# Two attention layers in split fp32: output products gathered ahead of PV, first and last steps reordered, identity transposes on TensorE

## The chip, the cores and the metric

The kernel runs on one core of a Trainium2 chip. The metric is the device time of one execution in microseconds; the kernel before takes 1301.23 us (median of three runs, 1300.67 to 1302.61). Engines: PE is TensorE (PEld its weight loads), DVE VectorE, ACT ScalarE, POOL GpSimd, SP the engine that issues most DMAs. Within an engine the instructions run in the order of its program.

## The reference

16 sequences of 64 tokens (1024 tokens) with 512 features go through two layers. Each layer adds to x a cross attention on its layer norm, then a feed-forward part on the layer norm of that.

```python
x = x + L0_xattn(layernorm(x), ctx)      # 32 query heads, 8 key/value heads of 128, biases, no mask
x = x + L0_ffn(layernorm(x))             # base product plus 8 experts of rank 16, gated
x = x + L1_xattn(layernorm(x), ctx)      # the same heads, rotary positions, mask, no biases
x = x + L1_ffn(layernorm(x))             # 4 streams mixed by a 4x4 matrix made by 50 Sinkhorn iterations
# attention, per key/value head g with its four query heads:
q, k, v = z @ Wq + bq, ctx @ Wk + bk, ctx @ Wv + bv
o = softmax(q k^T / sqrt(128)) v;  x += concat(o) @ Wo + bo
```

## The kernel before, in words

Every fp32 product is made of three products of rounded fp32 parts: a tensor is split in hi (rounded) and lo (the rest), and hi x hi, hi x lo and lo x hi are summed in PSUM (`split_product`, lines 377 to 384; its three matmuls have the lines 381, 382 and 383). With an inner size of 512 such a product is 12 matmuls of 512 columns. ScalarE writes the hi parts (it rounds while it copies), and VectorE or GpSimd subtracts for the lo parts: for weights `split_hi` (L721) and `split_lo` (L966), for the normalised input `norm_hi` (L708) and `norm_lo` (L1126), for the attention output L798 and `o_low` (L1192).

An attention layer runs over 8 groups (a key/value head with its four query heads) and two halves of 512 tokens (h = 0, 1): 16 steps s = 2g + h. Groups 1 to 6 are a hardware loop; group 0 and group 7 are written out, `first` marks step 0 and `last` step 15. `make_scores` (L460) multiplies the keys with the queries of this step, and ScalarE copies the result to SBUF (L755); `turn_scores` (L470) transposes it back so that VectorE can take maxima and sums; ScalarE exponentiates (L759), GpSimd normalises (L1004). In the meantime TensorE makes the queries and keys of the next step (`project_qk`: four query products and one key product). Then it turns the probabilities (L506) and the values (L511), makes the output products of the step before (`project_out`, four tiles of 128 tokens: x gets Wo times o), and multiplies probabilities and values (PV, L539): two halves d = 0, 1 of 12 matmuls each, 64 rows deep, which ScalarE and VectorE take out as o_hi and o_lo. VectorE adds the output products to x (`add_out`, L1147). In layer 0 ScalarE takes queries and keys out of PSUM with their biases (`copy_qk`); in layer 1 VectorE multiplies them with cos and sin (`turn_qk`, L1137 to L1139) and GpSimd adds the two terms (`turn_add`, L990).

The order in a step of the loop is: scores, value product, turning the scores, four query products and the key product, turning probabilities and values, output products 0 and 1, PV half 0, output products 2 and 3, PV half 1. In step 15 the output products 0 and 1 take the place of the query and key products. PSUM has eight banks: two of scores, and six of a ring of which `bank(s, j)` gives number (15 (s mod 2) + j) mod 6.

The order is written out by hand on each engine; engines wait for each other by counting semaphores. DMAs go through SP's queue in order. Weights for the next group are loaded once their lo parts exist.

The start of layer 0: `first_projections` (L549) makes the first key and value product from the context, as its four chunks arrive; the layer norm of the first half (`norm_nat`) is turned by TensorE (`norm_turn`, L397), split, and multiplied with Wq, whose parts ScalarE splits (L716) after z_hi. The second half's norm is turned in two pieces behind the third and fourth query product. The mask comes in by way of the buffer of the probabilities, and VectorE makes it to a byte mask (L1234) before the first scores may be stored there. The rotary tables for layer 1 are gathered by eight indirect DMAs (L1049), turned by TensorE in step 0 (`turn_tables`, L439) and copied by ScalarE to cos and sin (L739). The bias row of Wo is loaded in the buffer of raw Wo (`bias_rows`, L212), and GpSimd adds it to x (`add_bias`, L983).

## Time and profile before

| | us |
|---|---|
| median of 3 runs | 1301.23 (1300.67 to 1302.61) |
| the profiled execution | 1299.3 |
| its span | 1297.5 |
| TensorE busy | 1193.2 |
| VectorE busy | 751.0 |
| ScalarE busy | 434.6 |
| GpSimd busy | 407.6 |

The mean granted clock of TensorE is 0.970 of full speed over the span. A busy time is the sum of an engine's instructions without overlap. Of the span's last part (behind the second layer's attention) the Sinkhorn iterations on VectorE take most. In a timeline a row is one instruction or several alike in a row; the start is that of the first.

### The profile page before, as it was taken

What the parts mean: (1) busy time and instruction counts of PE and PEld (TensorE: products, weight loads), DVE (VectorE), ACT (ScalarE), POOL (GpSimd) and SP (SyncE); (2) the same over time, 40 slices, a digit from 0 to 9 for tenths busy, and PEclk for the clock granted to TensorE, in tenths of its full rate; (3) what the DMA queues carried; (4) which work ended last, traced back from release to release, by engine and by line L of the source; (5) the groups of instructions that cost most, each with busy time, mean ns of one, the idle gap of its engine ahead of it and who ended that gap; (6) DMA issues with size and microseconds to landing.
All of it is one profiled execution on the core that took longest, in us unless ns stands there. A gap on an engine that the chain in (4) does not pass through costs nothing.

```text
span 1297.5 us, 17537 instructions
## 1 busy us (share of the span) xinstructions
PE 1193.2 (92%) x6248; PEld 944.9 (73%) x6248; DVE 751.0 (58%) x1820; ACT 434.6 (33%) x760; POOL 407.6 (31%) x255
## 2 busy tenths in 40 slices
PE   6899999999999999999999999999999999996404
PEld 5778888888887888777777888888888888875201
DVE  6333333333333333476886666666666667678999
ACT  4543333333323343423232323232313232246304
POOL 4532222130313131340472525252535353220002
PEclk9999999999999999999999999999999999998757
DMA  6320202020202020010220202011010200000001
GB/s 203 114 81 1 81 0 81 0 73 8 73 8 73 8 73 1 10 57 1 82 73 9 73 9 72 8 44 37 15 65 0 81 0 35 1 3 1 0 0 65
DMA packets 45236, 52.56 MB, mean 41 GB/s; under 512 B 7568, under 2 KB 24592, under 8 KB 45200
## 3 DMA queue, kind: packets, MB, share of 16 engines
q1 hardware_dynamic: 44240, 51.02, 11.8%
q0 software_dynamic: 384, 1.05, 0.3%
q8 instruction: 21, 0.34, 0.1%
q14 instruction: 15, 0.12, 0.0%
q10 hardware_dynamic: 576, 0.02, 0.0%
HBM read 49.99 MB, written 2.10 MB: 40 GB/s over the span
## 4 chain that ended last, share of the span: by engine, by line
PE 83%; DVE 12%; ACT 2%; issue 1%; POOL 1%; DMA 0%; DVEq 0%; SPq 0%; ACTq 0%
PE ring L381 23%; PE ring L383 22%; PE ring L382 22%; PE ring L539 4%; PE scores L460 4%; DVE rot L1409 2%; DVE rot L1405 2%; PE scores L506 2%; PE scores L470 2%; DVE rot L1407 2%; PE ring L511 1%; POOL wo_lo L966 1%; PE scores L397 1%; DMA rot<-in_ctx_t 0%; DVE ring L1450 0%
## 5 line engine op out<-in xcount | busy, mean ns | idle before, releaser
L381 PE MATMUL ring<-wo_hi,o_hi 128*128 128x512 f32 x512 | 207.1, 405 | 3.1 <-POOL wo_lo L966 3.0
L381 PE MATMUL ring<-z_hi,wq_hi 128*128 128x512 f32 x512 | 203.5, 398 | 2.8 <-POOL wq_lo L975 2.8
L382 PE MATMUL ring<-wo_lo,o_hi 128*128 128x512 f32 x512 | 200.4, 391 | 0.0
L383 PE MATMUL ring<-z_hi,wq_lo 128*128 128x512 f32 x512 | 200.2, 391 | 0.0
L382 PE MATMUL ring<-z_lo,wq_hi 128*128 128x512 f32 x512 | 199.9, 390 | 0.0
L383 PE MATMUL ring<-wo_hi,o_lo 128*128 128x512 f32 x512 | 199.9, 390 | 0.0
L1147 DVE TENSOR_TENSOR x<-ring,x 128x512 f32<-128x512 f32 x128 | 88.4, 691 | 162.2 <-PE ring L383 162.1
L1004 POOL TENSOR_TENSOR probs<-probs,row_inv_sb 128x512 f32<-128x512 f32 x64 | 65.5, 1044 | 332.9 <-DVE row_inv_sb L1177 332.9
L798 ACT ACTIVATE o_hi<-ring 128x512 fp32r<-128x512 f32 x128 | 71.1, 597 | 272.0 <-PE ring L539 272.0
L1186 DVE TENSOR_TENSOR probs_t_lo<-scores,probs_t_hi 128x512 fp32r<-128x512 f32 x64 | 41.2, 686 | 172.7 <-ACT probs_t_hi L777 172.1
L1192 DVE TENSOR_TENSOR o_lo<-ring,o_hi 128x512 fp32r<-128x512 f32 x128 | 83.8, 687 | 79.5 <-ACT o_hi L798 79.3
L381 PEld LDWEIGHTS ring<-wo_hi,o_hi 128*128 128x128 f32 x512 | 96.1, 188 | 26.7 <-issue 3.4
L381 PEld LDWEIGHTS ring<-z_hi,wq_hi 128*128 128x128 f32 x512 | 96.5, 188 | 22.2 <-DVE z_lo L1126 3.0
L383 PEld LDWEIGHTS ring<-wo_hi,o_lo 128*128 128x128 f32 x512 | 96.1, 188 | 21.6
L383 PEld LDWEIGHTS ring<-z_hi,wq_lo 128*128 128x128 f32 x512 | 96.5, 188 | 20.8
L382 PEld LDWEIGHTS ring<-z_lo,wq_hi 128*128 128x128 f32 x512 | 96.7, 189 | 19.6 <-issue 0.2
L966 POOL TENSOR_TENSOR wo_lo<-wo_raw,wo_hi 128x2048 fp32r<-128x2048 f32 x16 | 73.5, 4597 | 117.1 <-ACT wo_hi L721 117.1
L382 PEld LDWEIGHTS ring<-wo_lo,o_hi 128*128 128x128 f32 x512 | 96.3, 188 | 18.1
L966 POOL TENSOR_TENSOR wq_lo<-wq_raw,wq_hi 128x2048 fp32r<-128x2048 f32 x15 | 69.1, 4610 | 90.4 <-ACT wq_hi L721 90.4
L990 POOL TENSOR_TENSOR q<-rot 128x512 f32<-128x512 f32 x64 | 82.5, 1289 | 45.9 <-DVE rot L1139 45.7
L759 ACT ACTIVATE probs<-probs 128x512 f32<-128x512 f32 x64 | 39.4, 633 | 147.0 <-DVE probs L1167 147.0
L777 ACT ACTIVATE probs_t_hi<-scores 128x512 fp32r<-128x512 f32 x64 | 34.7, 595 | 153.3 <-PE scores L506 153.3
(257 smaller groups left out, 2124.8 us busy)
## 6 DMA issues: line engine op xcount, KB each, us to landing
wq_raw<-in_wq SPq DMA_DIRECT2D x16, 1024.0 KB, 7.1
wo_raw<-in_wo SPq DMA_DIRECT2D x16, 1024.0 KB, 5.3
wk_raw<-in_wkv SPq DMA_DIRECT2D x8, 256.0 KB, 5.9
wv_raw<-in_wkv SPq DMA_DIRECT2D x8, 256.0 KB, 2.7
wk_raw<-in_wk SPq DMA_DIRECT2D x8, 256.0 KB, 7.3
wv_raw<-in_wv SPq DMA_DIRECT2D x8, 256.0 KB, 2.8
out_x<-x SPq DMA_DIRECT2D x8, 256.0 KB, 2.2
rot<-in_ctx_t SPq DMA_DIRECT2D x4, 256.0 KB, 6.0
```

Source lines behind the costliest of these rows:

```text
L381: pe.matmul(dst, hi_a[c], hi_b[c], start=(c == 0), stop=False)
L382: pe.matmul(dst, hi_a[c], lo_b[c], start=False, stop=False)
L383: last = pe.matmul(dst, lo_a[c], hi_b[c], start=False, stop=stop and c == n - 1)
L460: mm = pe.matmul(scores[S * odd:S * odd + S, d, (b % 2) * GH * S:(b % 2 + 1) * GH * S], k[:, seq * S:seq * S + S], q_by_seq[:, seq].rearra ...
L539: mm = pe.matmul(bank(h, 11 + 2 * d + odd)[:, cols], v[rows, b, :], probs_t[rows, b, :], start=start, stop=stop)
L798: act.activation(o_view(o_hi, b // 2, b % 2), pv_bank(h, b // 2, b % 2), ACT.Copy)\
L966: pool.tensor_tensor(lo[:], raw[:], hi[:], ALU.subtract).then_inc(done, 1)
L990: pool.tensor_tensor(q_by_seq[:, :, i, :] if i < GH else by_seq(k[:]), by_seq(rot[:, b, :]), by_seq(rot[:, 2 + b, :]), ALU.add)\
L1004: pool.tensor_tensor(probs[:, hp], probs[:, hp], row_inv_sb[:, hp, :].unsqueeze(2).broadcast_to([P, HB, S]), ALU.mult)\
L1147: dve.tensor_tensor(x[:, tile, :], bank(1 - h_prev, 7 + i), x[:, tile, :], ALU.add).then_inc(a["o_added"], 1)
L1186: dve.tensor_tensor(turned_heads(probs_t_lo, hp), scores[:, hp, :].rearrange("p (b n) -> p b n", n=P), turned_heads(probs_t_hi, hp), ALU.s ...
L1192: dve.tensor_tensor(o_view(o_lo, b // 2, b % 2), pv_bank(h, b // 2, b % 2), o_view(o_hi, b // 2, b % 2), ALU.subtract).then_inc(a["o_split ...
```

## The change

- **Loop steps.** All four output products come before PV; the two PV halves follow each other. VectorE does the four additions before the four o_lo.
- **Step 0.** The values are turned right behind the scores, the probabilities before the last product of `project_qk` (in layer 0 the last query product, in layer 1 the key product). In layer 0 the key product for the second half moves between making and turning the scores, and the scores wait for six instead of eight split tiles, since the tiles 2 and 3 of the second half's norm are turned in two ring banks; both tables are turned together before PV, ScalarE copies cos and VectorE sin. In layer 1 VectorE's rotation of the key goes behind the lo parts of the probabilities.
- **Last group.** wo_hi is split ahead of the four o_hi, behind a wait for the step's output products, instead of behind the third o_hi.
- **Start.** Wq is split before z_hi. The bias row has a buffer of its own, SP's wait for the bias additions is gone, and four of the eight additions move behind the first normalised probabilities.
- **Identity transposes.** TensorE turns the identity 20 times ahead of the first product and 4 times ahead of each of the next three context products, into a bank of the scores that is written anew later.

```diff
@@ -47,7 +47,7 @@
-FOUR_BANKS = {0: (0, 1), 7: (3, 4)}
+FOUR_BANKS = {0: (0, 1), 1: (2, 3), 7: (3, 4)}
...
+        bo_row = sb("bo_row", [P, D])
...
-        bias_rows = (wo_raw[:, 0, :], probs_flat[:, 0:D])
+        bias_rows = (bo_row[:], probs_flat[:, 0:D])
...
@@ -328,7 +336,6 @@ (sync)
-            sp.wait_ge(bias_added, TILES)
             load_wo(0, 0)
...
@@ -392,12 +399,15 @@ (tensor, norm_turn)
+                    if m == 1 and t == 2:
+                        pe.wait_ge(att[0]["qk_read"], 1)
+                        pe.wait_ge(att[0]["vt_out"], 1)
...
@@ -413,10 +423,14 @@ (project_qk)
+                    if before_last is not None and not keys and i == GH - 1:
+                        before_last()
                     split_product(dst_of(1 + i), ...).then_inc(a["qk_ready"], 1)
-                if prologue and layer_of(a):
-                    norm_turn(5, (0, 1))
+                if not keys:
+                    return
+                if before_last is not None:
+                    before_last()
...
@@ -450,7 +464,7 @@ (make_scores)
-                        pe.wait_ge(z_split, HT * (4 * layer_of(a) + 2))
+                        pe.wait_ge(z_split, HT * (4 * layer_of(a) + 2) - (2 if tables_too else 0))
...
@@ -476,21 +490,42 @@ (step)
                 elif not layer_of(a):
-                    pe.wait_ge(tables_out, 4)
+                    pe.wait_ge(sin_out, 2)
...
                 if first:
                     make_scores()
-                    if not layer_of(a):
-                        pe.wait_ge(ctx_lo_done, KC + 2)
-                        pe.wait_ge(a["vt_out"], 1)
+                if tables_too:
+                    pe.wait_ge(ctx_lo_done, KC + 2)
+                    split_product(bank(0, 1 + GH), chunks(wk_hi), chunks(wk_lo),
+                                  chunks(ctx_hi, half(1)), chunks(ctx_lo, half(1))).then_inc(a["qk_ready"], 1)
                 turn_scores()
+                if first:
+                    turn_values()
+                if tables_too:
+                    pe.wait_ge(z_split, HT * 2)
...
                     project_qk(a, 1 - h, lambda j: bank(h, j), new_set=(n + 1 if h else None),
-                               previous=(None if first else s * 4 - 4))
+                               previous=(None if first else s * 4 - 4), keys=not tables_too,
+                               before_last=(turn_probs if first else None))
+                if not first:
+                    turn_probs()
+                if not first:
+                    turn_values()
...
-                if last:
-                    project_out(a, lambda j: bank(h, j), (2,))
                 if not last:
                     pe.wait_ge(a["qk_read"], s * 5 + 10)
+                if not first:
+                    project_out(a, lambda j: bank(h, j), (2,) if last else (2, 3))
                 if tables_too:
                     turn_tables(0)
+                    turn_tables(1)
...
-                    if d == 0 and not first:
-                        project_out(a, lambda j: bank(h, j), (3,) if last else (2, 3))
+                    if d == 0 and last:
+                        project_out(a, lambda j: bank(h, j), (3,))
                     if d == 0 and tables_too:
-                        turn_tables(1)
-                        pe.wait_ge(tables_out, 2)
+                        pe.wait_ge(cos_out, 2)
...
@@ (first_projections)
+                def keep_warm(count):
+                    for _ in range(count):
+                        pe.transpose(scores[:, 0, 0:P], ident[:], ident[:])
+
+                keep_warm(20)
                 for dst, hi, lo, hi_done, lo_done in pairs:
                     pe.wait_ge(hi_done, 1)
                     for c in range(KC):
+                        if c and hi is wk_hi:
+                            keep_warm(4)
...
@@ -754,33 +792,55 @@ (scalar, step)
+                tables_too = first and not layer_of(a)
+                if tables_too:
+                    act.wait_ge(a["qk_ready"], 6)
+                    act.activation(k[:], bank(0, 1 + GH), ACT.Identity, bias=qk_bias[:, GH:GH + 1]).then_inc(a["qk_read"], 1)
+                elif first:
+                    values_out()
+                if first:
+                    values_hi()
                 for hp in range(2):
                     act.wait_ge(a["shifted"], s * 2 + hp + 1)
                     act.activation(probs[:, hp], probs[:, hp], ACT.Exp, scale=SCALE).then_inc(a["exp_done"], 1)
...
-                if not layer_of(a) and not last:
+                if tables_too:
+                    queries_out(a, 6, 0, (0, 1, 2))
+                elif not layer_of(a) and not last:
                     copy_qk(a, g + h, s * 5 + 5, h)
...
                 if tables_too:
-                    tables_result(0)
+                    queries_out(a, 6, 0, (3,))
+                if not first:
+                    values_hi()
+                if tables_too:
+                    act.wait_ge(tables_ready, 1)
+                    for i in range(2):
+                        act.activation(in_tiles(cos, i), of_tiles(table_bank[i]), ACT.Copy).then_inc(cos_out, 1)
...
-                if tables_too:
-                    tables_result(1)
+                early_wo = isinstance(g, int) and g == GROUPS - 1
+                if h == 0 and early_wo:
+                    act.wait_ge(a["op_ready"], s * 4)
+                    split_hi(wo_raw, wo_hi, wo_in, n_wo + 1 + layer_of(a), wo_hi_done)
                 for b in range(PAIRS):
...
-                    if h == 0 and b == 2:
+                    if h == 0 and b == 2 and not early_wo:
                         split_hi(wo_raw, wo_hi, wo_in, n_wo + 1 + layer_of(a), wo_hi_done)
...
@@ (scalar, attention)
                     norm_root(0)
+                    split_wq_hi_parts(1)
                     norm_hi(0)
-                    split_wq_hi_parts(1)
...
@@ (gpsimd)
+                if first and not layer_of(a):
+                    add_bias(1)
...
             add_bias(0)
-            add_bias(1)
...
@@ (vector, step)
+                if first:
+                    values_low()
                 if layer_of(a) and not last:
-                    turn_qk(a, s * 5 + 5, h, 1 - h, 1 - h)
+                    turn_qk(a, s * 5 + 5, h, 1 - h, 1 - h, range(GH if first else GH + 1))
...
                 probs_t_low(0)
                 probs_t_low(1)
+                if first and layer_of(a):
+                    turn_qk(a, s * 5 + 5, h, 1 - h, 1 - h, (GH,))
+                if not first:
+                    values_low()
+                if first and not layer_of(a):
+                    dve.wait_ge(tables_ready, 2)
+                    for i in range(2):
+                        dve.tensor_copy(in_tiles(sin, i), of_tiles(table_bank[2 + i])).then_inc(sin_out, 1)
...
                 elif not first:
-                    add_out(a, s, 1 - h, (0, 1))
+                    add_out(a, s, 1 - h)
                 o_low((0, 1))
...
-                if not first and not last:
-                    add_out(a, s, 1 - h, (2, 3))
                 o_low((2, 3))
```

## Rows read from the trace of the kernel before

**Rows 1.** The page, part 1: busy time, share of the span, instructions.
```profile
PE 1193.2 (92%) x6248; PEld 944.9 (73%) x6248; DVE 751.0 (58%) x1820; ACT 434.6 (33%) x760; POOL 407.6 (31%) x255
```

**Rows 2.** TensorE's waits: who waited for whom, total, times, longest.
```profile
PE ring L539 <- DVE v_lo L1198: 4.3, 2, 3.0
...
PE ring L381 <- POOL wo_lo L966: 3.0, 2, 1.5
```

**Rows 3.** TensorE's timeline, loop step: start, duration, engine, line, operation.
```profile
85.91 0.39 PE L382 MATMUL ring<-wo_lo,o_hi 128*128 128x512 f32 x1
...
90.92 0.39 PE L383 MATMUL ring<-wo_hi,o_lo 128*128 128x512 f32 x1
91.23 0.38 PE L539 MATMUL ring<-probs_t_hi,v_hi 64*128 64x256 f32 x2
...
92.14 0.50 PE L381 MATMUL ring<-wo_hi,o_hi 128*128 128x512 f32 x1
...
98.74 1.95 PE L460 MATMUL scores<-q,k 128*64 128x256 f32 x16
```

**Rows 4.** TensorE's timeline, first step of layer 1.
```profile
659.21 0.39 PE L539 MATMUL ring<-probs_t_hi,v_hi 64*128 64x256 f32 x2 [2.97 <-DVE v_lo L1198]
...
660.84 1.95 PE L460 MATMUL scores<-q,k 128*64 128x256 f32 x16
```

**Rows 5.** ScalarE's timeline, end of a loop step with h=0.
```profile
132.51 0.60 ACT L798 ACTIVATE o_hi<-ring 128x512 fp32r<-128x512 f32 x1 [5.52 <-PE ring L539]
...
135.28 1.09 ACT L755 ACTIVATE probs<-scores 128x512 f32<-128x512 f32 x2
```

**Rows 6.** TensorE's timeline, the same stretch.
```profile
132.41 1.95 PE L460 MATMUL scores<-q,k 128*64 128x256 f32 x16
...
137.15 1.04 PE L470 MATMUL scores<-ident,probs 128*128 128x128 f32 x8
```

**Rows 7.** TensorE's and GpSimd's timelines, last steps of the two layers.
```profile
543.70 0.47 PE L381 MATMUL ring<-wo_hi,o_hi 128*128 128x512 f32 x1 [1.51 <-POOL wo_lo L966]
...
1145.03 1.03 PE L506 MATMUL scores<-ident,probs 128*128 128x128 f32 x8
...
545.85 2.04 POOL L1004 TENSOR_TENSOR probs<-probs,row_inv_sb 128x512 f32<-128x512 f32 x2 [1.83 <-DVE row_inv_sb L1177]
...
1143.23 2.05 POOL L1004 TENSOR_TENSOR probs<-probs,row_inv_sb 128x512 f32<-128x512 f32 x2 [3.43 <-DVE row_inv_sb L1177]
```

**Rows 8.** Windows: length, busy us by engine, clock, DMA share, GB/s.
```profile
22.80:26.10 3.30, 3.30 (x8) 2.56 (x9) 2.96 (x10) 2.13 (x4) 3.30 (x3) 0.50 0.34 49
...
641.00:659.20 18.20, 15.24 (x75) 12.60 (x74) 17.65 (x30) 5.53 (x9) 8.48 (x7) 1.00 0.17 55
```

**Rows 9.** Loads of raw Wq up to 30 us.
```profile
L300 SPq DMA_DIRECT2D wq_raw<-in_wq x1: 534/534/534, 6.6 to 6.6; - x1
...
DMA to landing us min/median/max: 9.1/9.1/9.1
```

**Rows 10.** ScalarE's timeline, start of the kernel.
```profile
18.59 1.09 ACT L708 ACTIVATE z_hi<-scores 128x512 fp32r<-128x512 f32 x2 [4.15 <-PE scores L397]
...
20.51 2.21 ACT L716 ACTIVATE wq_hi<-wq_raw 128x512 fp32r<-128x512 f32 x4
...
58.78 2.13 ACT L739 ACTIVATE cos<-ring 128x512 f32<-128x512 f32 x2
60.64 1.98 ACT L721 ACTIVATE wq_hi<-wq_raw 128x2048 fp32r<-128x2048 f32 x1
```

**Rows 11.** VectorE's timeline, start of the kernel.
```profile
20.43 1.28 DVE L1126 TENSOR_TENSOR z_lo<-ring,z_hi 128x512 fp32r<-128x512 f32 x2
```

**Rows 12.** TensorE's timeline, start of the kernel.
```profile
22.66 0.67 PE L381 MATMUL ring<-z_hi,wq_hi 128*128 128x512 f32 x1 [2.80 <-POOL wq_lo L975]
...
39.00 1.95 PE L460 MATMUL scores<-q,k 128*64 128x256 f32 x16 [1.75 <-DVE z_lo L1126]
...
69.78 1.09 PE L470 MATMUL scores<-ident,probs 128*128 128x128 f32 x8 [1.63 <-ACT probs L755]
```

More of the change, by code:

```diff
@@ L478, in step, with turn_probs, turn_values @@
                     pe.wait_ge(wv_lo_done, n + 1)
+                def turn_probs():
+                    for hp in range(2):
+                        pe.wait_ge(a["probs_ready"], s * 2 + hp + 1)
+                        for b in range(PAIRS):
+                            mm = pe.transpose(scores[:, hp, tok(b)],
+                                              probs[:, hp, 2 * b:2 * b + 2, :].rearrange("p b k -> p (b k)"), ident[:])
+                        mm.then_inc(a["pt_ready"], 1)
+                def turn_values():
+                    pe.wait_ge(a["vt_out"], s + 1)
+                    for b in range(PAIRS):
+                        mm = pe.transpose(bank(h, 6)[:, tok(b)], v_t[:, tok(b)], ident[:])
+                    mm.then_inc(a["vtr_ready"], 1)
                 if first:
@@ L759, in step @@
                     act.activation(probs[:, hp], probs[:, hp], ACT.Exp, scale=SCALE).then_inc(a["exp_done"], 1)
[L760 to L766 removed]
+                if not first:
+                    values_out()
                 if last and not layer_of(a):
@@ L992, in turn_add, with step @@
                         .then_inc(a["qk_out"], 1)
-            def step(a, g, h, last=False):
+            def step(a, g, h, first=False, last=False):
                 s = g * 2 + h
@@ L1027, in attention @@
                     turn_add(a, 0, 0)
-                step(a, 0, 0)
+                step(a, 0, 0, first=True)
                 step(a, 0, 1)
```

69 lines of the change are left out of this document (32 added, 37 removed).

## The prediction

> **What bounds the kernel now.** I read the busy shares first: TensorE is busy for 92% of the span [rows 1], so a change pays where TensorE waits, where it runs at half clock, or where its own stream costs more than its work. The list of TensorE's waits comes next [rows 2]. Those which this change can reach are small: v_lo 4.3 us in two places (the first step of each layer) and wo_lo 3.0 us in two places (the last step of each layer); the start of the kernel has four more, which I come to below. In the loop there is no wait at all, so I then read one step instruction by instruction [rows 3]. The reader is to see that the switch between the 512-column products and the 64-row products of probabilities and values (PV) costs time though nothing waits: the matmuls of two output products follow each other every 0.228 us (85.91 to 90.92, 22 intervals), but a PV half starts 0.31 us after the last of them, and the next product 0.91 us after that (91.23 to 92.14).
>
> **The loop steps.** Old order: two output products, PV half 0, two output products, PV half 1, scores. New order: four output products, both PV halves, scores. The old stretch runs from 90.92 (last product before PV) to 98.74 (scores): 7.82 us [rows 3]. The new one is the 24 matmuls of two products at 0.228 = 5.47, 0.31 to start PV, and both halves together. The trace shows them together once, in the first step of layer 1: 659.21 to 660.84, 1.63 us for 24 matmuls [rows 4], against 2 x 0.91 apart. Sum 7.41, a gain of 0.41 us a step. It applies to steps 1 to 14 of each layer, 28 in all: **11.5 us**. Bounds: 0.2 a step if only the PV block shortens (1.82 to 1.63), so 5.3, and 0.45 a step, 12.6, at the other end.
>
> What could be late in its place: PV half 1 waits for the first two output additions, which VectorE still does first; VectorE now does all four additions before the four o_lo, and the next user of o_lo is the second query product of the next step, far off. ScalarE is the tight one. In a step with h=0 its queue holds o_hi twice, the split of wo, o_hi, and the two score copies; from 132.51 to 136.37 that is 3.86 us [rows 5], and TensorE began to make the scores at 132.41, 0.10 ahead of that first o_hi, and turned them at 137.15, 4.74 later [rows 6]. Now four o_hi stand there. Two more cost 0.98 (two of them in 1.09 less overlap), but the first starts at the end of half 0, about 0.7 sooner. Net 0.28: the copies end 4.24 after the scores begin, slack 0.50. So I cost this at nothing; the cover is gone if the queue grows by half a microsecond.
>
> **The last steps.** For the last group wo_hi is now split before the o_hi evictions, as soon as the fourth output product is done, some 1.7 us sooner than behind the third o_hi (0.31 + 0.91 of PV half 1 and 0.49 of o_hi). wo_lo on GpSimd takes 4.6 us after it and TensorE waits 1.5 us for it in each layer [rows 2, 7]. In layer 0 the start at 543.70 moves to 542.2, and the two products end at 547.75; the normalised probabilities are there at 546.9 and 547.9 (545.85 with 2.04 for two), the second half needed at 548.2: **1.5 us** gained. In layer 1 masking makes them later: they end at 1145.28 and TensorE began to turn them at 1145.03 [rows 7], so they are due as the old wait ends: **0.1 us**. Ends for both together: 0 and 3.0.
>
> **The first step of layer 1.** Turning the values moves ahead of the query products, turning the probabilities ahead of the key product, and VectorE does the key's rotation last. VectorE is busy 17.65 of the 18.20 us before PV [rows 8], and its work is only reordered: PV now waits for the key's rotation instead of v_lo. **0.0**, ends -0.3 and +0.5.
>
> **The start.** I follow TensorE from the normalised input on.
> - Wq: ScalarE splits it before z_hi instead of after. It lands at about 15.75 (issued at 6.65 on SP, 9.1 to landing [rows 9]) and takes 2.2 us [rows 10], to 18.0 (ScalarE has nothing else ready then). z_hi then starts at 18.0 at the earliest; z_lo ended at 21.71 [rows 11] for a z_hi that started at 18.59 [rows 10], so the first query product starts at 21.2 rather than 22.66 [rows 12]: 1.45 sooner if the transposes are through by then, 0.85 if they are as late as now.
> - Clock: it was at its lower level (1.2 GHz) from 22.8 to 26.1 [rows 8], after TensorE had stood idle for 2.8 us [rows 12]; eight products took 0.43 instead of 0.23, 1.6 us lost. The 20 transposes of the identity run as soon as the identity is made, in time in which TensorE waits for the first load; 12 more stand between the four context products, which wait for the DMA anyway (at the lower clock they delay the fourth by an estimated 0.6 us). They can bring the clock up earlier. But then the first products end earlier too, and the idle stretch before the query products grows from 2.8 to about 3.8 us, and no transposes stand in it. So I take the same 1.6 us of loss again: 0 for this edit.
> - The second half's transposes 2 and 3 use ring banks, so the scores need only the first two z_lo. The scores waited 1.75 us for the last z_lo before they began at 39.00 [rows 12]; they can now start at 37.25, less 1.45: 35.8. That is 3.2 us ahead.
> - Scores 1.9, key product 2.73 (it fills the wait for the score copies), turning scores 0.87 (eight transposes, 1.04 with the tail of the last one [rows 6]) and values 0.44, three query products 8.2, turning probabilities 0.87, last query product 2.73: 53.55. New: TensorE now waits for that product's copy, 0.9 by the 0.60 of an eviction [rows 5] and its semaphores. So 54.45. Both tables, 1.75: 56.2. PV half 0 to 57.15; half 1 waits for cos, ScalarE's 2.13 us [rows 10] after the first table: 57.55. Scores of step 1 at 58.45.
> - ScalarE after cos: wq_hi and wk_hi 2.35, three o_hi 1.5, wo_hi 1.8 (as large as wq_hi), o_hi 0.5, copies 1.2 [rows 5, 10]: scores are turned at 64.9. They were at 69.78, after a wait of 1.63 [rows 12]. sin moved to VectorE, which has nothing to do then: this is what shortens the queue. Gain **4.9 us**.
> GpSimd's table gathers start when the last transpose is through, so they move forward with it; four of the eight bias additions, formerly ahead of them, go behind the normalised probabilities. On SP the wait for those additions is gone, so wo and the second set of weights are fetched some 15 us sooner, behind the same transfers in the queue. Nothing waits for either. Ends for the start: 2.5 (lower clock all along, gathers late) and 7.5 (no lower clock before the query products).
>
> **Sum.** 11.5 + 1.5 + 0.1 + 0.0 + 4.9 = 18.0 us. The profiled execution took 1299.3 (span 1297.5 and 1.8 around it), so it would take 1281.3; the median of the three runs is 1301.23, 1.9 above it, and from it I forecast **1283.2 us**. The tail after the second layer, where TensorE waits for other engines, is not touched and only starts sooner.
>
> **The clock and the Trainium skill.** The trace shows the lower level after an idle stretch and the full level as products follow each other [rows 8]. The Trainium skill (TensorE: Matmul & The Clock Gate, "What's actually happening") says the engine is throttled by default and activity releases it, and on that the trace agrees. Taken as a promise that dummy work pays, it would make the query products start at 2.4 GHz; that is the second rival, and its price is from rows.
>
> **Rivals.**
> 1. Forecast, 1283.2: chance 0.58.
> 2. The clock stays up through the gap before the query products: eight products lose nothing (1.6) and the spread of the start's upper end applies, another 0.8: 1280.8. For it: something runs in most of the time before. Against it: the gap grows and stays empty. Chance 0.18.
> 3. The identity transposes don't raise the clock: then they only delay the fourth context product by 0.6, and the transposes stay where they are, 0.6 less from Wq: 1284.4. Chance 0.08.
> 4. The switch cost does not go away (the next product pays what the removed one paid): the loop gives nothing, 1294.7. Against it: [rows 4]. Chance 0.12.
> 5. Slower: in h=0 steps ScalarE's four evictions and the wo split come in one burst beside PV and scores. If each took twice as long, the queue would grow by 4 x 0.49 + 1.8 = 3.8 us, less the 0.5 of slack: 3.3 us in each of 14 steps, 46 us, 1301 - 18 + 46 = 1329. It decides the sign from 1.3 us a step (18.0 / 14). Against it: an eviction beside the scores takes 0.60 now [rows 5]. Chance 0.04.
>
> **Range.** 1277 to 1292: the bounds of the terms around the forecast, and rivals 2 and 3 inside it; rival 4 and 5 are outside, 0.16. About 0.2% (2.6 us) can be told from no change. Faster 0.93 (rivals 1 to 4 but for an ill end of the fourth), within 0.2% 0.03 (that end), slower 0.04.
>
> **What would show it.** In the trace after: in loop steps no product between the PV halves and a step shorter by 0.41 us; in h=0 steps no wait for the score copies; no wait for wo_lo; layer 1's last probabilities waited for instead, and its first PV waiting for the key's rotation; first query product near 21.2, still at the lower clock; step 1's scores turned near 64.9. A gain under 7 us says that the switch cost stayed; a new wait of the score turns for ScalarE in every second step says that the queue had no slack.

## The result, and the profile after

The changed kernel takes 1282.61 us (median of 4 runs, 1279.82 to 1283.44) against 1300.95 (median of 4, 1298.99 to 1302.61): a ratio of 0.9856, 95% interval 0.9835 to 0.9876, so 18.3 us less, where 1283.2 was forecast. It is faster by more than the 0.2% that can be told. The profiled execution took 1282.88, span 1281.1, which is 16.4 less than the span before.

The page's busy row and the list of TensorE's waits, changed kernel (who waited for whom, us in total, times, longest):

```profile
PE 1186.0 (93%) x6280; PEld 950.4 (74%) x6280; DVE 746.9 (58%) x1822; ACT 429.2 (34%) x758; POOL 405.4 (32%) x255
...
PE ring L569 <- DVE rot L1200: 2.8, 1, 2.8
...
PE scores L484 <- ACT probs L793: 1.8, 2, 1.1
...
PE scores L498 <- POOL probs L1064: 1.2, 2, 0.9
```

Against [rows 1], TensorE has 32 matmuls more (the 32 transposes of the identity) and is busy 7.2 us less. Against [rows 2], the waits for v_lo and wo_lo are gone; in their places stand the wait for the rotation of the key before layer 1's first PV and the one for the normalised probabilities in layer 1's last step. Both had been named.

A loop step, TensorE's timeline of the changed kernel (start, duration, engine, line, operation):

```profile
91.78 0.39 PE L389 MATMUL ring<-wo_lo,o_hi 128*128 128x512 f32 x1
92.00 0.39 PE L390 MATMUL ring<-wo_hi,o_lo 128*128 128x512 f32 x1
92.32 0.39 PE L569 MATMUL ring<-probs_t_hi,v_hi 64*128 64x256 f32 x2
...
93.73 0.28 PE L569 MATMUL ring<-probs_t_hi,v_lo 64*128 64x256 f32 x2
93.94 1.95 PE L474 MATMUL scores<-q,k 128*64 128x256 f32 x16
```

Four products run up to 92.00, PV starts 0.32 later, takes 1.62 and the scores follow. This is the block of 1.63 of [rows 4], where [rows 3] have two of 0.91. No row of TensorE in the loop shows a wait.

Start of the changed kernel, TensorE:

```profile
1.54 4.53 PE L585 MATMUL scores<-ident 128*128 128x128 f32 x20 [1.54 <-POOL ident L1100]
...
15.97 1.04 PE L407 MATMUL ring<-ident,q 128*128 128x128 f32 x8
20.47 0.79 PE L388 MATMUL ring<-z_hi,wq_hi 128*128 128x512 f32 x1 [3.46 <-DVE z_lo L1187]
21.06 0.63 PE L389 MATMUL ring<-z_lo,wq_hi 128*128 128x512 f32 x1
...
65.44 1.09 PE L484 MATMUL scores<-ident,probs 128*128 128x128 f32 x8 [1.13 <-ACT probs L793]
```

Against [rows 12]: the first query product at 20.47 instead of 22.66, the scores of step 1 turned at 65.44 instead of 69.78. The transposes of the identity are there, and so is an idle stretch of 3.46 us ahead of the query products. ScalarE's row where the split of Wq begins, as Wq lands (the first two of its four parts):

```profile
15.22 1.15 ACT L754 ACTIVATE wq_hi<-wq_raw 128x512 fp32r<-128x512 f32 x2 [1.34 <-DMA wq_raw<-in_wq]
```

Two stretches of the changed kernel at the lower clock, as windows (length, busy us by engine with counts, granted clock, DMA share, GB/s), and TensorE around the second:

```profile
19.65:26.48 6.83, 6.01 (x14) 4.75 (x15) 6.48 (x14) 3.45 (x6) 5.35 (x6) 0.50 1.19 277
647.70:651.12 3.42, 3.42 (x26) 2.44 (x26) 1.97 (x3) 2.90 (x4) 3.42 (x2) 0.50 0.02 5
...
646.95 0.39 PE L569 MATMUL ring<-probs_t_hi,v_hi 64*128 64x256 f32 x2 [2.75 <-DVE rot L1200]
647.17 0.28 PE L569 MATMUL ring<-probs_t_lo,v_hi 64*128 64x256 f32 x2
...
648.00 0.42 PE L569 MATMUL ring<-probs_t_lo,v_hi 64*128 64x256 f32 x2
648.22 0.42 PE L569 MATMUL ring<-probs_t_hi,v_lo 64*128 64x256 f32 x2
```

The kernel before had the first kind once, with 8 matmuls [rows 8]; now there are 14 in it, at 0.43 instead of 0.23. The second is new: PV starts at full speed after 2.75 us of idle time, and 0.75 us later its pairs follow each other every 0.21 instead of 0.12.

**The gain by place**, from the starts of the scores of each step in both traces. They cut the span into pieces that can be subtracted from one another:

| piece | before | after | gain | forecast |
|---|---|---|---|---|
| start, to the turning of step 1's scores | 69.78 | 65.44 | 4.34 | 4.9 |
| one step of the loop, 28 times | 33.67 | 33.23 | 0.433 each, 12.1 | 0.41 each, 11.5 |
| layer 0's last step to layer 1's first (between the starts of their scores) | 101.16 | 99.53 | 1.6 | 1.5 |
| layer 1's first step (two intervals, 0.43 of loop gain taken out) | 56.96 | 57.80 | -1.3 | 0.0 |
| layer 1's last step (scores to the transposes after it) | 27.38 | 27.31 | 0.1 | 0.1 |
| the rest, after the second attention | 137.93 | 138.45 | -0.5 | 0 |
| sum | | | 16.3 (span: 16.4) | 18.0 |

### The profile page after: what moved, and what is told of

Read it like the earlier page. It is cut to its first block, busy times and chain, and to the rows that moved or that the text cites. A ratio compares the mean times of both kernels' runs of the same rounds, so it can differ in the third digit from the quotient of the medians.

```text
span 1281.1 us, 17600 instructions
## 1 busy us (share of the span) xinstructions
PE 1186.0 (93%) x6280; PEld 950.4 (74%) x6280; DVE 746.9 (58%) x1822; ACT 429.2 (34%) x758; POOL 405.4 (32%) x255
## 4 chain that ended last, share of the span: by engine, by line
PE 83%; DVE 12%; ACT 2%; issue 1%; DMA 1%; SPq 0%; DVEq 0%; POOL 0%; ACTq 0%
PE ring L388 23%; PE ring L389 22%; PE ring L390 22%; PE scores L474 4%; PE ring L569 4%; DVE rot L1481 2%; DVE rot L1477 2%; PE scores L484 2%; PE scores L498 2%; DVE rot L1479 2%; PE ring L506 1%; PE scores L407 1%; DMA wq_raw<-in_wq 1%; DVE z_lo L1187 1%; DVE ring L1522 0%
## 5 line engine op out<-in xcount | busy, mean ns | idle before, releaser
L388 PE MATMUL ring<-wo_hi,o_hi 128*128 128x512 f32 x512 | 203.3, 397 | 0.1
L860 ACT ACTIVATE o_hi<-ring 128x512 fp32r<-128x512 f32 x128 | 68.0, 601 | 249.6 <-PE ring L569 249.6
L1261 DVE TENSOR_TENSOR o_lo<-ring,o_hi 128x512 fp32r<-128x512 f32 x128 | 81.1, 684 | 48.6 <-ACT o_hi L860 48.4
```

The lines of the kernel that those rows point to most:

```text
L388: pe.matmul(dst, hi_a[c], hi_b[c], start=(c == 0), stop=False)
L860: act.activation(o_view(o_hi, b // 2, b % 2), pv_bank(h, b // 2, b % 2), ACT.Copy)\
L1261: dve.tensor_tensor(o_view(o_lo, b // 2, b % 2), pv_bank(h, b // 2, b % 2), o_view(o_hi, b // 2, b % 2), ALU.subtract).then_inc(a["o_split ...
```

## The experiments

Three questions were left by the traces: whether the loop's order alone carries its 12 us, what the transposes of the identity are worth, and where the 1.3 us in layer 1's first step went. Each kernel ran beside the kernel before on the same chip (medians of the latter 1299.32, 1300.25 and 1300.12 us for the three sets of four, 9 runs each), and each median is of 4 or 5 runs.

**The loop's order alone** (in the kernel before):

```diff
-                if last:
-                    project_out(a, lambda j: bank(h, j), (2,))
                 if not last:
                     pe.wait_ge(a["qk_read"], s * 5 + 10)
+                if not first:
+                    project_out(a, lambda j: bank(h, j), (2,) if last else (2, 3))
...
-                    if d == 0 and not first:
-                        project_out(a, lambda j: bank(h, j), (3,) if last else (2, 3))
+                    if d == 0 and last:
+                        project_out(a, lambda j: bank(h, j), (3,))
...
-                    add_out(a, s, 1 - h, (0, 1))
+                    add_out(a, s, 1 - h)
```

> The kernel before with one edit: in steps 1 to 14 of each layer all four output products stand ahead of PV and the two PV halves together, VectorE adds four tiles and then makes o_lo. Theory (the switch between 512-column products and 64-row PV costs time in TensorE's stream): 28 steps shorter by 0.43 us, 12.1 us in all, so 1289 us, and step 15 and the start as before. Rival (the loop step got shorter because the rest of the change took something off it, or the gain sits in the first and last steps): under 4 us, 1297 us or more.

Measured: 1289.41 us, ratio 0.9924 (0.9910 to 0.9937), 9.9 less. Its loop steps take 33.23 us, the same as in the changed kernel, so the order gives its 12.1. The rest is in its layer 1's first step, TensorE:

```profile
653.13 0.39 PE L539 MATMUL ring<-probs_t_hi,v_hi 64*128 64x256 f32 x2 [2.96 <-DVE v_lo L1198]
...
654.51 0.32 PE L539 MATMUL ring<-probs_t_hi,v_lo 64*128 64x256 f32 x2
654.76 3.58 PE L460 MATMUL scores<-q,k 128*64 128x256 f32 x16
```

The scores take 3.58 instead of 1.95. This kernel has the old order of layer 1's first step, so the lower clock there does not come from the change's new order. By pieces: 12.1 of loop, 0.3 of start, less 1.55 here and 0.3 in each last step, is 10.3 of the span's 10.4. The last 0.3 is a small loss of the new order in the last steps (layer 0's 101.46 instead of 101.16, layer 1's 27.63 instead of 27.38), which the early split of wo more than pays back.

**PV in three parts** (in the changed kernel: one output product after each of the first two pairs of PV, so two switches more in each of 28 steps):

```diff
-                if not first:
-                    project_out(a, lambda j: bank(h, j), (2,) if last else (2, 3))
+                if last:
+                    project_out(a, lambda j: bank(h, j), (2,))
...
+                        if d == 0 and not first and not last:
+                            project_out(a, lambda j: bank(h, j), (2 + b,))
```

> The changed kernel with PV split in three in steps 1 to 14: output products 0 and 1, PV pair 0, output product 2, PV pair 1, output product 3, PV half 1. The work is the same; TensorE switches to PV three times instead of once. Theory (each further switch costs 0.43 us): 28 x 2 x 0.43 = 24 us more than the changed kernel, 1306.7 us, with no waits. Rival (the gain came of the order of the evictions and of VectorE's additions, which are kept here): 1283 to 1286 us.

Measured: 1306.72 us, ratio 1.0056 (1.0042 to 1.0069). TensorE in one of its steps:

```profile
85.64 0.39 PE L390 MATMUL ring<-wo_hi,o_lo 128*128 128x512 f32 x1
85.96 0.38 PE L569 MATMUL ring<-probs_t_hi,v_hi 64*128 64x256 f32 x2
86.18 0.28 PE L569 MATMUL ring<-probs_t_lo,v_hi 64*128 64x256 f32 x2
86.30 0.28 PE L569 MATMUL ring<-probs_t_hi,v_lo 64*128 64x256 f32 x2
86.51 0.50 PE L388 MATMUL ring<-wo_hi,o_hi 128*128 128x512 f32 x1
86.85 0.40 PE L389 MATMUL ring<-wo_lo,o_hi 128*128 128x512 f32 x1
...
89.49 0.39 PE L569 MATMUL ring<-probs_t_hi,v_hi 64*128 64x256 f32 x2
```

The scores of its loop steps stand 34.13 us apart: one, two and three blocks of PV give 33.23, 33.67 and 34.13, so a switch there and back costs 0.43 to 0.46 us with nobody waiting. One sees of what it is made: 0.32 from the last product to PV instead of 0.23; the first PV pair 0.22 instead of 0.12 and the last 0.21; and of the products behind PV the first interval is 0.34 and the next ten are 0.233 on average (before, 92.14 to 97.52 for 23 intervals is 0.15 us more than 23 x 0.2275). That is 0.09 + 0.10 + 0.09 + 0.15 = 0.43. The last term is not special to PV: in the kernel before, query products right behind transposes start with an interval of 0.31 and value products right behind the scores with one of 0.34, and the next ten are 0.229 to 0.231 on average. What the extra block costs is one more such start. The Trainium skill (TensorEngine Tiling (Array Packing), Key Properties) says that changing the tiling mode drains TensorE; PV uses 64 rows and the products 128, and the delay at the border is what these rows show. That this is its cause was not tested by itself.

**Without the transposes of the identity** (changed kernel):

```diff
-                keep_warm(20)
...
-                        if c and hi is wk_hi:
-                            keep_warm(4)
```

> The changed kernel without any transpose of the identity (20 ahead of the first product and 4 ahead of each of three context products are gone). Theory (they raise the clock early, and it falls again in the gap before the query products): the context products run at 1.2 GHz until about 16 us, the normalised input is turned about 2.5 us later, which ScalarE's split of Wq hides nearly all; the gap before the query products is shorter, so the clock is down for less time or not at all there. Time within 1 us of the changed kernel, 1281.6 to 1283.6. Rival (the identity transposes are worth what they were put in for): 2 us or more slower, 1284.6 or more, with the first query product late by as much.

Measured: 1282.17 us, ratio 0.9867 (0.9852 to 0.9882), no different from the changed kernel. TensorE, and the window of the first query products:

```profile
21.21 0.50 PE L388 MATMUL ring<-z_hi,wq_hi 128*128 128x512 f32 x1 [2.43 <-DVE z_lo L1184]
...
19.00:28.00 9.00, 6.79 (x30) 5.62 (x31) 8.66 (x17) 5.62 (x10) 6.67 (x6) 1.00 1.11 249
```

The first products run at the full clock here, although nothing had kept TensorE busy from 0 to 6.66 us; its first scores came at 34.31, 2 us sooner than with the transposes. The clock was at its full level from 13.4 us on, where about 16 was expected. It was at the lower level later, from 644.9 to 648.3, in layer 1's first step. What the transposes do is lengthen the idle stretch before the query products, since the products ahead of it end earlier: it is 3.41 to 3.46 us in the four executions that have them and no other filling there, and all four then ran at the lower clock; it is 1.90 to 2.43 us in the five without them, and two of these did.

**The gap filled too** (changed kernel, 28 more transposes between the normalised input's own and the first query product):

```diff
                 norm_turn(0)
+                for _ in range(28):
+                    pe.transpose(ring[:, 4, 0:P], ident[:], ident[:])
                 pe.wait_ge(z_split, HT)
```

> The changed kernel with 28 more transposes of the identity (3.0 us at the full clock) between the transposes of the first half's norm and the wait for its split, into a ring bank that the first query product then writes anew. Theory (the query products start at 1.2 GHz because TensorE was idle for 3.5 us before them, 14 matmuls at 0.43 instead of 0.23): the clock stays at 2.4 GHz, the first query product starts at 20.5 as before, and the fourth ends 2.8 us sooner; then the second half's norm on VectorE may become the last to arrive, so a gain of 1.5 to 2.8 us, 1280 to 1281. Rival (transposes don't hold the clock, or the start waits for VectorE and GpSimd anyway): no gain, 1282.6.

Measured: 1282.28 us, ratio 0.9868 (0.9853 to 0.9883). The clock stays at its full level through the start, the scores of step 1 are turned at 63.70 instead of 65.44, but the window 644.59 to 651.42 stands at 0.50: layer 1's first two intervals took 59.09 us, 1.3 more than in the changed kernel. Most of what the start won was lost there: its span is 1280.6 us, against 1281.1.

**Layer 1's first step filled** (22 transposes before its PV), once beside the filled gap and once with no other identity transpose at all:

```diff
+                if first and layer_of(a):
+                    pe.wait_ge(a["v_split"], 1)
+                    for _ in range(22):
+                        pe.transpose(ring[:, 0, 0:P], ident[:], ident[:])
                 if not last:
                     pe.wait_ge(a["qk_read"], s * 5 + 10)
```

> The changed kernel with 28 identity transposes in the gap before the first query product and 22 more in layer 1's first step, where TensorE waits 2.75 us for VectorE's rotation of the key before PV. With the gap at the start alone filled, the start was 1.7 us ahead of the changed kernel and layer 1's first step gave 1.6 to 1.7 back, at 1.2 GHz for 6.83 us. Theory A (the clock falls there because TensorE stands idle, and transposes in the wait hold it): TensorE stays at 2.4 GHz through 642 to 655, the changed kernel's 1.3 us lost there and the 1.7 us at the start are both kept, 1282.4 - 3.0 = 1279.5 us. Theory B (the drop comes whatever fills the wait, or moves to the next idle stretch): 1282.3, no different from the kernel with one gap filled. Theory C (the transposes come late and delay PV): 1283.5 or more.

> The changed kernel without the identity transposes at the start, and with 22 in layer 1's first step before PV. Without those at the start it took 1282.17 us, its clock stayed up through the gap before the query products and was at 1.2 GHz for 3.4 us in layer 1's first step. Theory A (filling the wait holds the clock there): that stretch's 1.3 to 1.5 us comes back, 1280.8 us, and no lower clock in the trace from 640 to 660. Theory B (the drop only moves): 1282.2.

> The changed kernel itself, beside the other three on one chip: 1282.4 us. It is the base against which differences of 1 to 3 us among them are read; its trace should again have the lower clock near 19.7 to 26.5 and near 647.7 to 651.1. If the place or the length of these stretches differs from execution to execution, differences of one stretch (1.3 to 2.8 us) between single traces mean little and only the medians count.

> The changed kernel without identity transposes at the start and with 22 in layer 1's first step, a second time: it took 1278.89 us and its trace never left 2.4 GHz before the second layer's end. If that is a property of the program, 1278.9 again and no lower clock from 0 to 1160. If the lower stretches come and go between executions of one program, single executions up to 1282.2 (one of the five was there), and the trace may show one. It is also the quiet base for the next two.

Measured: both places filled 1280.14 us (1279.17 to 1281.65), ratio 0.9845 (0.9832 to 0.9859); layer 1's alone 1278.89 (1278.45 to 1282.20), 0.9841 (0.9828 to 0.9855), and again 1279.25 (1278.94 to 1280.23), 0.9837 (0.9824 to 0.9850); the changed kernel beside the first two 1283.49 (1280.20 to 1283.55), 0.9862 (0.9847 to 0.9877). TensorE and a window with layer 1's fill alone:

```profile
641.17 2.56 PE L553 MATMUL ring<-ident 128*128 128x128 f32 x22
644.09 0.39 PE L573 MATMUL ring<-probs_t_hi,v_hi 64*128 64x256 f32 x2 [0.35 <-DVE rot L1201]
...
645.72 1.95 PE L474 MATMUL scores<-q,k 128*64 128x256 f32 x16
...
636.00:652.00 16.00, 15.65 (x113) 12.93 (x112) 11.26 (x19) 8.36 (x11) 11.77 (x7) 1.00 0.00 1
```

The 22 transposes end 0.35 us before the key's rotation, so they delay nothing, and PV and the scores run at full speed: the two intervals take 56.32 us instead of 57.80, so 1.5 is back. Over all 10 runs this kernel has a mean of 1279.5, the changed one over its 8 runs 1282.4: 2.9 us less. By the traces 1.5 of it is in layer 1's first step and the rest in the start. The intervals of the ratios overlap in part, so a gain is likely but its size is open. It is the fastest kernel here.

**The sin table back on ScalarE**, in the changed kernel and on the base with layer 1's fill:

```diff
+                if tables_too:
+                    act.wait_ge(tables_ready, 2)
+                    for i in range(2):
+                        act.activation(in_tiles(sin, i), of_tiles(table_bank[2 + i]), ACT.Copy).then_inc(sin_out, 1)
                 early_wo = isinstance(g, int) and g == GROUPS - 1
...
-                if first and not layer_of(a):
-                    dve.wait_ge(tables_ready, 2)
-                    for i in range(2):
-                        dve.tensor_copy(in_tiles(sin, i), of_tiles(table_bank[2 + i])).then_inc(sin_out, 1)
```

> The changed kernel with the sin table copied by ScalarE (behind the weight splits, ahead of the four o_hi) instead of VectorE. Theory A (my reason for the start: ScalarE's queue between cos and the score copies sets when step 1's scores are turned, and moving sin off it shortens it by 2.13 us): the wait of 1.13 us before the turning of step 1's scores grows to about 3.3, turned at 67.6 instead of 65.44, 1284.5 us. Theory B (another engine sets it, the removed work was covered): unchanged, 1282.4.

> The same base with sin copied by ScalarE behind the weight splits. Put into the changed kernel this left the time the same, but in its trace the stretch from step 1's scores to their turning was 7.92 us instead of 6.05, and the start happened to have 3.4 instead of 6.8 us at the lower clock, which hides it. Theory A (the copy costs its place in ScalarE's queue): 7.9 us from scores to turning and 1278.9 + 1.9 = 1280.8 us. Theory B (a later wait absorbs it): 1278.9.

Measured: 1282.83 us, 0.9866 (0.9851 to 0.9881), and 1283.87, 0.9866 (0.9850 to 0.9883). The first median says "no difference", the second says 4.6 us; neither is the answer, which stands in the trace. ScalarE and TensorE of the first:

```profile
57.01 1.92 ACT L759 ACTIVATE wq_hi<-wq_raw 128x2048 fp32r<-128x2048 f32 x1
58.82 0.61 ACT L759 ACTIVATE wk_hi<-wk_raw 128x512 fp32r<-128x512 f32 x1
59.34 2.03 ACT L855 ACTIVATE sin<-ring 128x512 f32<-128x512 f32 x2
61.15 1.63 ACT L864 ACTIVATE o_hi<-ring 128x512 fp32r<-128x512 f32 x3
...
58.17 1.95 PE L474 MATMUL scores<-q,k 128*64 128x256 f32 x16
61.42 0.50 PE L388 MATMUL ring<-ctx_hi,wv_hi 128*128 128x512 f32 x1 [1.31 <-ACT sin L855]
66.09 0.65 PE L484 MATMUL scores<-ident,probs 128*128 128x128 f32 x4 [1.65 <-ACT probs L793]
```

Scores to their turning: 7.92 us, and 7.90 in the second kernel, against 6.05 in the changed one. The copy costs 1.87 of its 2.03 us there, near theory A's 2.13; the change's move of sin to VectorE is worth that. In the first trace two other differences hid it. Against the second trace of the changed kernel, its start was 1.78 us ahead (scores of step 1 at 58.17 instead of 59.95), because Wq landed 0.5 sooner and the lower clock lasted for 3.4 us instead of 6.8; and layer 1's first step had no lower clock, which is another 1.5. The part after the second attention took 1.1 more; there the clock took 1.6, in the first product of layer 1's feed-forward part. TensorE there, first in this execution, then in the second one of the changed kernel:

```profile
1156.92 0.50 PE L388 MATMUL ring<-z_hi,wv_hi 128*128 128x512 f32 x1 [1.90 <-DVE z_lo L1191]
...
1162.22 0.66 PE L705 MATMUL ring<-ident,v_t 128*128 128x128 f32 x4 [0.69 <-ACT v_t L948]
...
1158.32 0.50 PE L388 MATMUL ring<-z_hi,wv_hi 128*128 128x512 f32 x1 [1.90 <-DVE z_lo L1187]
...
1162.03 0.66 PE L705 MATMUL ring<-ident,v_t 128*128 128x128 f32 x4 [0.69 <-ACT v_t L944]
```

The same product with the same wait ahead of it takes 5.30 us in the one and 3.71 in the other; the clock was at its lower level from 1157.99 to 1161.40 in the one. In the second kernel, whose median is 4.6 above its base's, the traces differ by 4.7: 1.9 for the copy, 1.8 in the start (a stretch of 3.4 us at the lower clock, less a Wq that landed 0.6 sooner) and 1.0 after the second attention.

**wo split late** (on the base with layer 1's fill):

```diff
-                if h == 0 and early_wo:
-                    act.wait_ge(a["op_ready"], s * 4)
-                    split_hi(wo_raw, wo_hi, wo_in, n_wo + 1 + layer_of(a), wo_hi_done)
...
-                    if h == 0 and b == 2 and not early_wo:
+                    if h == 0 and b == 2:
```

> The kernel of the run before this one, with wo split behind the third o_hi eviction as in the kernel before. Theory A (my term: 1.5 us in layer 0's last step, 0.1 in layer 1's): TensorE waits for wo_lo again, about 1.5 us in each layer, and the normalised probabilities of layer 1 are no longer waited for; 1278.9 + 1.6 = 1280.5 us. Theory B (the last steps' gain of 1.67 in the changed trace is the reordering of layer 0's other work): 1278.9.

Measured: 1284.19 us, ratio 0.9872 (0.9855 to 0.9889), 3.7 above theory A's time. The traces of the two kernels differ by 5.2 us of span, in four pieces: layer 0's last step 101.44 instead of 99.53 (1.91), layer 1's 27.63 instead of 27.30 (0.33), step 1's scores at 59.28 instead of 57.86 (1.42, with a stretch at the lower clock from about 22 to 25 that the base had not), and the part after the second attention 139.9 instead of 138.4 (1.5). Only the first two, 2.2 us, are where the edit is; they bear out theory A, with 1.9 + 0.3 for 1.5 + 0.1. The last piece is the clock again: it was at the lower level from 1158.61 to 1162.02, and the feed-forward part's first product took 5.30 us to the next transposes instead of 3.72.

**The loop's order with layer 1's fill** (the first experiment's kernel and a fill that starts once the third query is rotated):

```diff
+                if first and layer_of(a):
+                    pe.wait_ge(a["qk_read"], s * 5 + 8)
+                    for _ in range(22):
+                        pe.transpose(ring[:, 1, 0:P], ident[:], ident[:])
                 if not last:
                     pe.wait_ge(a["qk_read"], s * 5 + 10)
```

> The kernel before with the loop's new order alone, and 22 identity transposes in layer 1's first step before the wait for v_lo. The loop's order alone gave 9.9 us where 28 steps x 0.43 = 12.0 were to come, and its trace had 3.4 us at the lower clock in two places (36.9 and 654.7) where the kernel before has one (22.8). Theory A (the missing 2 us are the stretch in layer 1's first step, which follows the idle 3 us before PV in the old order too): none there now, 1300.2 - 12.0 = 1288.2 us or less by 0.3 to 0.5. Theory B (the loop gives less in layer 1 or under the other steps): 1289.4 to 1290.3, the loop steps in the trace shorter by less than 0.43 us.

Measured: 1289.03 us, ratio 0.9908 (0.9892 to 0.9925). The two intervals take 56.50 us instead of 58.05: 1.55 back, and no lower clock there. That the median fell by only 0.4 against the first experiment's has the same reason as above: in its profiled execution the start was 1.3 later, and the part after the second attention was 1.6 longer, by the same stretch at the lower clock in its first product (5.31 us instead of 3.70).

**Starts and layer 1's first step, over all 14 profiled executions.** "Scores" is the start of step 1's scores; the L1 column is the length of layer 1's first two intervals; "at 1.2 GHz" is the length of a stretch at the lower clock, in us. The L1 column holds one loop step, which is 0.43 longer in the kernel before and 0.9 longer with PV in three.

| executions | scores at | at 1.2 GHz before 45 us | L1, us | at 1.2 GHz in L1 |
|---|---|---|---|---|
| before | 62.74 | 3.4 | 56.96 | 0 |
| loop only; with L1 fill | 62.50; 63.83 | 3.4; 3.4 | 58.05; 56.50 | 3.4; 0 |
| after; again; PV in three; sin on ScalarE | 59.39; 59.95; 58.45; 58.17 | 6.8; 6.8; 3.4; 3.4 | 57.80; 57.80; 58.62; 56.32 | 3.4; 3.4; 3.4; 0 |
| no identity transposes | 57.35 | 0 | 57.76 | 3.4 |
| L1 fill only, twice; late wo; sin on ScalarE | 56.51; 57.86; 59.28; 59.66 | 0; 0; 3.4; 3.4 | 56.32; 56.30; 56.32; 56.31 | 0; 0; 0; 0 |
| gap filled; both filled | 57.66; 56.66 | 0; 0 | 59.09; 56.30 | 6.8; 0 |

By means: 63.0 with the old start, 59.0 with the changed one, 58.1 for the five without identity transposes, 57.2 with the gap filled. Executions of the same code before 45 us differ by up to 3.2 us (56.51 to 59.66), so one pair of traces measures no edit of the start to better than that.

Most of this spread has two sources. Wq lands anywhere from 15.10 to 16.51 us in the eleven executions with the new start. From there to step 1's scores it is 41.35 to 41.41 us in all five that had no lower clock before 45 us, 42.7 to 43.8 in the four with a stretch of 3.4, and 44.2 in the two with 6.8.

## Why the prediction was right, and where its steps were not

The total came out 0.6 us beside the median, and the likeliest case was the one that happened. The steps:

- **Loop steps**, right. The forecast took three terms from rows of the old trace, [rows 3, 4], set their sum of 7.41 us against the old 7.82 and got 0.41; measured 0.433, in all 28 steps. The other 0.02 are in the 24 matmuls of two products, which take 5.44 us (86.56 to 92.00 in the changed kernel) instead of 5.47. That the old switch's cost would stay (rival 4) and that ScalarE would choke (rival 5) both fell: not one wait for the score copies in any step of the loop. The sum for ScalarE was right, though its list has one o_hi too many (in [rows 5] one stands ahead of the split of wo, not two): in the step after 127.17, where the scores begin, the copies end 4.23 us later and the scores are turned at 4.77, where 4.24 and 4.74 were forecast.
- **Last steps**, right by sum, made of two terms of which one was not seen. The early split of wo gives 1.9 in layer 0 and 0.3 in layer 1; the loop's order takes back 0.3 in each. 1.5 and 0.1 were forecast, 1.6 and 0.1 measured. In layer 1 the normalised probabilities became the limit, as forecast: waits of 0.88 and 0.35 at 1127.50 and 1128.50.
- **Layer 1's first step**, the step that failed. It was costed at 0.0 (ends -0.3 and +0.5) with VectorE's queue alone, and of the queue that was true: the wait went from 2.97 [rows 4] to 2.75 and changed its name from v_lo to the key's rotation. With the clock at its full level in both, the new order is even worth 0.2 (56.50 with the loop's order and the fill, 56.30 to 56.32 with the changed kernel's). What I left out is the clock. Three microseconds of idle TensorE can be followed by 1.2 GHz in the very next instructions; it hit 6 of the 8 profiled executions without a fill and none of the 6 with one, costs about 1.5 us (2.8 once, with the longer stretch), and it so happened that the profile before had been one of the two that it spared. The mechanism was in my own text, two paragraphs further down, for the start: an idle stretch of 2.8 us followed by 3.3 us at 1.2 GHz. I did not apply it to a wait of the same length elsewhere.
- **Start**, the mechanism right, the clock's term undersized. 4.34 instead of 4.9 in this pair of traces. Wq came at 15.2 instead of 15.75, so the first product was at 20.47 and not at 21.2, as early as Wq let it. But "the same 1.6 us of loss again" became 14 matmuls at 0.43 instead of 8: 14 x 0.20 = 2.8, which puts the first scores at 36.35 instead of 35.8 and step 1's at 59.39 instead of 58.45. The two waits that the prediction added, for the query copy and for cos, were 0.78 and 0.43 where 0.9 and 0.40 were forecast. From step 1's scores to their turning it took 6.05, not the 6.45 forecast. Over the means of the table, the start gains 4.0 to step 1's scores and 1.0 behind them (69.78 - 62.74 = 7.04 before, 6.05 after), 5.0 together: the forecast lies nearer to the mean than to this pair. Of the start's edits only sin's move and the identity transposes were tested by themselves; what Wq's earlier split, the earlier key product and the freed bias row each gave was not.
- **The identity transposes**, costed at nothing: right, and for the reason given, that none stands in the gap. They do raise the clock (it is at its full level from 6.0 us on, before from 15.9), so rival 3's premise fell; rival 2, that the clock stays up through the gap, was wrong for all four executions with the changed kernel's own start, and came true in three of the five without the transposes. The Trainium skill (TensorE: Matmul & The Clock Gate, What you observe and What's actually happening) says that activity releases the throttle and that the point of the transition varies from run to run; the first is seen at 6.0 us, and the second too: over the six executions with these transposes the full level comes between 4.3 and 7.1 us. A stretch at the lower level costs 1.5 to 2.8 us by the rows.
- **The rest**, costed at nothing ("only starts sooner"). It was 0.5 longer, and among the 14 profiled executions it lies anywhere from 137.9 to 139.9 us, for kernels with no edit there. Most of that is the clock: six of the 14 had a stretch of 3.4 us at the lower level in the feed-forward part's first product, which then took 5.2 to 5.3 us instead of 3.7, and these six are the ones of 139.4 us and more; the other eight have 137.9 (the two with the old start) or 138.4 (the six with the new one). The pair before and after has no such stretch; of its 0.5, 0.44 is a longer wait of TensorE for the Sinkhorn part (61.24 instead of 60.80), whose cause stays open.

So 0.6 us too much from the start, 1.3 in layer 1's first step and 0.5 in the rest stand against 0.7 too little in the loop and the last steps: 16.4 where 18.0 were summed. That the median met the forecast nevertheless comes from a profiled execution before that lay 1.7 below the median of its kernel (1299.3 and 1300.95), while the changed kernel's lay 0.3 above. The agreement to 0.6 us is partly luck; the working was good to about 2.

## What to carry to other kernels

A switch between matmuls that use 128 rows and matmuls that use 64 costs time with no wait in the profile (0.43 us here, 12 us over 28 steps): count the switches in a loop before looking for waits, and put work of one shape together. Dummy work for the clock paid here only in the idle stretch just ahead of dense work, sized to end before the real wait does; put at the start of the kernel, with an idle gap behind it, 32 transposes were worth nothing, while 22 in a later wait of 2.8 us took back 1.5. Where an edit is worth 1 to 3 us, cut both traces at landmarks and compare the piece in which it lies: of the medians here one pointed the wrong way and two to more than twice the size.

## What the runs showed of the hardware that was not expected

- The fall of the clock is not bound to the program: the same instructions with the same idle time (2.7 to 3.0 us) in layer 1's first step are followed by 1.2 GHz in some executions and not in others, behind the second attention even an idle time of 1.9 us (6 of 14), and a start at full clock can be followed by a longer low stretch later in the kernel (gap filled: 0 and then 6.8 us). The clock also falls after work has begun again: at 647.70, 0.75 us into PV, which had started at 646.95.
- Products behind any other kind of matmul start slowly: the first interval is 0.31 to 0.34 us, the next ten are 0.229 to 0.233 on average instead of 0.2275, behind PV, behind transposes and behind the scores alike, with no other row to account for it. Each block of products in a stream pays this once.
